# Moving the refinement of the q,k norms to GpSimd, spreading the feed-forward over one more unit, and reordering the copies and score matmuls of a pipelined transformer kernel

**Trace summary.** One profiled execution on the slowest core, in us unless ns is written; L12 is line 12 of the kernel. 1 busy time (PEld: TensorE's weight loads), 2 busy tenths in 40 slices (PEclk: granted clock), 3 DMA queues, 4 the chain that ended last, 5 costly groups with the idle time before them and its releaser, 6 DMA issues.

```text
span 2690.8 us, 101304 instructions
## 1 busy us (share of the span) xinstructions
PE 2264.6 (84%) x38761; PEld 1665.3 (62%) x38761; DVE 2084.2 (77%) x6272; ACT 1441.8 (54%) x3309; POOL 1277.7 (47%) x1346
## 2 busy tenths in 40 slices
PE   5888888873888888888988888888888898888885
PEld 3766767762665666666656666666666666666663
DVE  4666666654988888888888888888888888888883
ACT  1222222221566666666666666666666666666664
POOL 3000000002655655656556556565565655655652
PEclk9555555555999999999999999999999999999997
DMA  1000000002100011000110001100011000110000
GB/s 65 3 3 3 3 3 3 2 2 86 30 26 21 22 31 51 23 22 23 54 29 20 24 20 55 28 24 24 20 52 32 20 24 20 32 30 22 20 24 20
DMA packets 44965, 68.48 MB, mean 25 GB/s; under 512 B 14804, under 2 KB 22668, under 8 KB 43664
## 3 DMA queue, kind: packets, MB, share of 16 engines
q1 hardware_dynamic: 43648, 65.42, 7.9%
q10 hardware_dynamic: 1168, 1.06, 0.1%
HBM read 21.37 MB, written 1.05 MB: 8 GB/s over the span
## 4 chain that ended last, share of the span: by engine, by line
DVE 41%; issue 18%; ACT 11%; PE 2%; ACTq 1%; DVEq 1%; POOL 1%; SPq 0%; DMA 0%; POOLq 0%
DVE t_nt L1153 5%; DVE t_ss L1132 5%; DVE t_ssub L1165 5%; DVE t_smax L1161 5%; DVE t_cosp L1139 4%; ACT t_sq L978 4%; DVE t_sinp L1145 4%; DVE t_sinp L1144 4%; DVE t_nt L1151 2%; DVE t_xs L1109 2%; ACT L1069 2%; DVE t_ss L1142 2%; ACT t_fa L1033 1%; ACT t_fg L1033 1%; DVE t_nv L1190 1%
## 5 line engine op out<-in xcount | busy, mean ns | idle before, releaser
L1256 POOL TENSOR_TENSOR t_cosp<-t_cosp,t_sinp 128x512 f32<-128x512 f32 x384 | 487.3, 1269 | 514.4 <-DVE t_sinp L1145 514.4
L1262 POOL TENSOR_TENSOR t_qkn<-t_cosp,t_rn 128x512 f32<-128x512 f32 x384 | 392.4, 1043 | 96.6 <-DVE t_rn L1155 96.6
L1132 DVE TENSOR_REDUCE t_ss<-t_sq 128x8 f32<-128x512 f32 x384 | 261.2, 680 | 217.0 <-ACT t_sq L978 208.8
L785 PE MATMUL p_qk<-t_wqkv,t_xs 128*128 (+1 forms) x768 | 372.4, 608 | 49.2 <-DVE t_xs L1109 29.4
L1007 ACT ACTIVATE t_prob<-t_ssub 128x512 f32<-128x512 f32 x192 | 121.0, 630 | 447.4 <-DVE t_ssub L1165 447.4
L538 POOL TENSOR_TENSOR hs<-h,halves 128x8 f32 (+1 forms) x256 | 53.8, 210 | 547.2 <-DVE h L434 547.2
L288 PEld LDWEIGHTS p_gates<-hp,whp 128*128 128x128 bf16 x6144 | 197.3, 105 | 161.5 <-DVE hp L432 121.9
L288 PE MATMUL p_gates<-hp,whp 128*128 128x8 bf16 x6144 | 211.4, 169 | 94.3 <-DVE hp L432 82.1
L1285 POOL TENSOR_TENSOR t_prob<-t_prob,t_pinv 128x512 f32<-128x512 f32 x192 | 200.4, 1044 | 182.3 <-DVE t_pinv L1174 182.3
L1139 DVE TENSOR_TENSOR t_cosp<-p_qk,t_tab 128x512 f32<-128x512 f32 x384 | 261.0, 680 | 0.0
L785 PEld LDWEIGHTS p_qk<-t_wqkv,t_xs 128*128 128x128 f32 x768 | 144.8, 194 | 172.6 <-issue 157.8
(11 more groups left out here) (174 smaller groups left out, 5210.0 us busy)
## 6 DMA issues: line engine op xcount, KB each, us to landing
t_vp<-t_vn SPq DMA_DIRECT2D x192, 192.0 KB, 2.4
t_wqkv<-in_wqkv SPq DMA_DIRECT2D x6, 1536.0 KB, 7.7
t_vp<-t_vn SPq DMA_DIRECT2D x192, 32.0 KB, 2.0
t_wo<-in_wo SPq DMA_DIRECT2D x6, 512.0 KB, 3.7
t_w<-in_w SPq DMA_DIRECT2D x6, 342.0 KB, 3.3
w<-in_e_w SPq DMA_DIRECT2D x2, 1024.0 KB
t_w<-in_w SPq DMA_DIRECT2D x6, 171.0 KB
xT<-in_xT SPq DMA_DIRECT2D x4, 256.0 KB, 6.4
```

The costliest lines, as they stand in the source:

```text
L785: pe.matmul(p_qk[j][:], xs[:, j * 128:(j + 1) * 128], wqkv[:, bass.ds(base, QK)], start=True, stop=True).then_inc(qk_mm, 1)
L1132: return dve.tensor_reduce(ss[:, j, :], sq[:, j, :].rearrange("p (h d) -> p h d", d=HD), AX.X, ALU.add)
L1256: pool.tensor_tensor(cosp[:, j, :], cosp[:, j, :], sinp[:, j, :], ALU.add).then_inc(add_ok, 1)
L1262: pool.tensor_tensor(qkn[:, j, :].rearrange("p (h d) -> p h d", d=HD), cosp[:, j, :].rearrange("p (h d) -> p h d", d=HD), rn[:, j, :].unsq ...
```

**Old kernel.**

- median of 3 runs: 2691.63 us (2691.36 to 2694.03)
- the profiled execution: its time, its span: 2692.66 us, 2690.8 us
- busy over the span: PE, DVE, ACT, POOL: 84%, 77%, 54%, 47%
- busy from 1000 to 2640 us: PE, DVE, ACT, POOL: 1429.26, 1378.75, 1050.27, 983.30 us of 1640
- granted TensorE clock from 1000 to 2640 us: 0.98
- steps in these 1640 us (runs of L1109): 40, so 41.0 us each
- chain that ended last, by engine: DVE 41%, issue 18%, ACT 11%, PE 2%, POOL 1%
- one step, rotate to rotate: g = 3, 0, 1, 2: 11.69, 9.43, 10.96, 8.80 us
- table loads around GELU (L1068, L1069), GELU itself: 1283, 1283, 845 ns

**Task.**

```python
def attn_layer(x, Wqkv, qs, ksc, Wo):
    q, k, v = heads(jnp.split(x @ Wqkv, 3, -1))
    q = l2norm(q) * qs; k = l2norm(k) * ksc          # per head, over 64 elements
    q = q * cos * scale + rotate_half(q) * sin * scale
    k = k * cos / scale + rotate_half(k) * sin / scale
    sim = mask(einsum('bhwie,bhwje->bhwij', q, k of two windows) * 8.0)
    out = softmax(sim) @ v of two windows
    return merge_heads(out) @ Wo
def ffn_layer(x, g, bln, W1, b1, W2, b2):
    xn = (x - mu) / jnp.sqrt(var + 1e-05) * g + bln
    a, gate = jnp.split(xn @ W1 + b1, 2, -1)
    return a * jax.nn.gelu(gate, approximate=False) @ W2 + b2
for i in range(DEPTH):
    x = attn_layer(shift_tokens(x), ...) + x
    x = ffn_layer(shift_tokens(x), ...) + x
```

**Change tried.** The Newton step of the norms leaves VectorE (`norms` is deleted) and becomes four operations on GpSimd between the additions and the scaling; the factor -0.5 goes into the clamp of `ss`, and Ln is scaled by -2 to match. The variance's Ln and Exp move from g = 0 to g = 1, layer norm and the first two thirds of the up projection from g = 1 to g = 2, the last third from g = 2 to g = 3, GELU from the end of g = 3 to the middle of g = 0 (ahead of the Ln and Exp of the norms), the down projection, its product on GpSimd and its residual from g = 0 to g = 1. The layer norm's inverse deviation, spread over both tiles of `rotate`, is all placed in the first. `shift_in` goes behind the softmax, and the score matmuls alternate between the two row halves.

```diff
 # TensorE: banks and waits of project, turn, mean and up follow the new units
-                for par in range(2):
-                    rows = slice(64 * par, 64 * par + 64)
-                    for hp in range(2):
-                        for r in range(2):
-                            for q in range(4):
...
+                for hp in range(2):
+                    for r in range(2):
+                        col = (hp * 2 + r) * 2 * WIN
+                        for q in range(4):
+                            t = (4 * (q // 2) + 2 * r + q % 2) * WIN
+                            for par in range(2):
+                                rows = slice(64 * par, 64 * par + 64)
                                 last = pe.matmul(p_s[q * WIN:(q + 1) * WIN, par, col:col + 2 * WIN],
...
-                if g == 1 and live(n - 2):
+                if g == 2 and live(n - 2):
                     pe.wait_ge(xn_ok, n - 1)
...
                     up(n - 2, 0, p_v)
                     q_out(n, g)
-                    pe.wait_ge(var_ok, n - 1)
                     up(n - 2, 1, p_a)
-                if g == 2 and live(n - 2):
-                    q_out(n, g)
-                    pe.wait_ge(up_ok, FCH * (n - 2) + 2)
-                    up(n - 2, 2, p_a)
+                if g == 3 and live(n - 2):
+                    v_out(n, g)
+                    pe.wait_ge(up_ok, FCH * (n - 2) + 1)
+                    up(n - 2, 2, p_v)
...
             def down(n, g):
-                if g == 0 and live(n - 3):
+                if g == 1 and live(n - 3):
...
 # ScalarE
-                act.activation(lns[:], ss[:], ACT.Ln, scale=RS * RS).then_inc(ln_ok, 1)
+                act.activation(lns[:], ss[:], ACT.Ln, scale=-2.0).then_inc(ln_ok, 1)
...
                     act.activation(var[:], p_a[:, 0:T], ACT.Identity, bias=ln_bias[:]).then_inc(var_ok, 1)
+                if g == 1 and live(n - 2):
+                    m = n - 2
                     act.wait_ge(var_ok, m + 1)
...
             def gelu(n, g):
-                if g == 3 and live(n - 2):
-                    act.wait_ge(up_ok, FCH * (n - 1))
+                if g == 0 and live(n - 3):
+                    act.wait_ge(up_ok, FCH * (n - 2))
...
                 feed_forward(n, g)
-                normalised(n, g)
+                gelu(n, g)
                 if has(n, g, 0):
                     inverse_norms(n, g)
+                normalised(n, g)
...
-                up_out(n, g, 1, 1, p_a)
-                up_out(n, g, 2, 2, p_a)
-                gelu(n, g)
+                up_out(n, g, 2, 0, p_v)
+                up_out(n, g, 2, 1, p_a)
+                up_out(n, g, 3, 2, p_v)
...
 # VectorE
                     if j == 0 and has(n, g, 1):
-                        dve.wait_ge(er_ok, u)
+                        dve.wait_ge(rn_ok, u)
...
-                    inverse_deviation(n, g, 2 * j)
+                    if j == 0:
+                        inverse_deviation(n, g, 0)
+                        inverse_deviation(n, g, 1)
...
-                        dve.tensor_scalar(ss[:], ss[:], 1e-24, None, ALU.max).then_inc(ss_ok, 1)
-                    inverse_deviation(n, g, 2 * j + 1)
+                        dve.tensor_scalar(ss[:], ss[:], 1e-24, -0.5 * RS * RS, ALU.max, ALU.mult).then_inc(ss_ok, 1)
+                    if j == 0:
+                        inverse_deviation(n, g, 2)
...
-            def norms(n, g):
-
-                u = 4 * n + g
-                dve.wait_ge(er_ok, u + 1)
-                dve.scalar_tensor_tensor(nt[:], ers[:], RS * RS, ers[:], ALU.mult, ALU.mult).then_inc(n_ch, 1)
-                dve.wait_ge(n_ch, 3 * u + 2)
-                dve.scalar_tensor_tensor(nt[:], nt[:], -0.5, ss[:], ALU.mult, ALU.mult).then_inc(n_ch, 1)
-                dve.wait_ge(n_ch, 3 * u + 3)
-                dve.scalar_tensor_tensor(rn[:], nt[:], 1.5, ers[:], ALU.add, ALU.mult).then_inc(rn_ok, 1)
...
             def inverse_deviation(n, g, k):
-                if g == 1 and live(n - 2):
+                if g == 2 and live(n - 2):
...
             def ffn_residual(n, g):
-                if g == 0 and live(n - 3):
+                if g == 1 and live(n - 3):
...
+                if has(n, g, 1):
+                    softmax(n, g)
                 if g == 3 and live(n + 1):
                     dve.wait_ge(v_mm, 4 * n + 4)
                     shift_in(n + 1)
-                if has(n, g, 0):
-                    norms(n, g)
-                if has(n, g, 1):
-                    softmax(n, g)
...
 # GpSimd, in normalised(), between the additions and the scaling
+                pool.wait_ge(er_ok, u + 1)
+                pool.tensor_tensor(nt[:], ers[:], ers[:], ALU.mult).then_inc(nt_ch, 1)
+                pool.wait_ge(nt_ch, 3 * u + 1)
+                pool.tensor_tensor(nt[:], nt[:], ss[:], ALU.mult).then_inc(nt_ch, 1)
+                pool.wait_ge(nt_ch, 3 * u + 2)
+                pool.tensor_tensor(nt[:], nt[:], three_halves[:], ALU.add).then_inc(nt_ch, 1)
+                pool.wait_ge(nt_ch, 3 * u + 3)
+                pool.tensor_tensor(rn[:], nt[:], ers[:], ALU.mult).then_inc(rn_ok, 1)
                 pool.wait_ge(rn_ok, u + 1)
...
-                if g == 0 and live(n - 3):
+                if g == 1 and live(n - 3):
                     m = n - 3
                     pool.wait_ge(gelu_ok, m + 1)
```

More of the change, by code:

```diff
@@ L592, in transformer @@
         nt = sb("t_nt", [128, TILES, 2 * GH])
+        three_halves = sb("t_three_halves", [128, TILES, 2 * GH])
         rn = sb("t_rn", [128, TILES, 2 * GH])
@@ L634, in transformer @@
         vp_ok = [sem(f"vp_ok{g}") for g in range(GROUPS)]
-        rot_ok, ss_ok, ln_ok, er_ok, n_ch, rn_ok = (
-            sem("rot_ok"), sem("ss_ok"), sem("ln_ok"), sem("er_ok"), sem("n_ch"), sem("rn_ok"))
+        rot_ok, ss_ch, ss_ok, ln_ok, er_ok, nt_ch, rn_ok = (
+            sem("rot_ok"), sem("ss_ch"), sem("ss_ok"), sem("ln_ok"), sem("er_ok"), sem("nt_ch"), sem("rn_ok"))
         add_ok, qkn_ok = sem("add_ok"), sem("qkn_ok")
@@ L790, in project @@
                     pe.wait_ge(v_ok, 4 * n + g)
-                    if g == 2 and live(n - 2):
+                    if g == 3 and live(n - 2):
                         pe.wait_ge(up_ok, FCH * (n - 2) + 1)
-                    if g == 1 and live(n - 3):
+                    if g == 0 and live(n - 3):
+                        pe.wait_ge(up_ok, FCH * (n - 2))
+                    if g == 2 and live(n - 3):
                         pe.wait_ge(ffn_ok, n - 2)
@@ L810, in turn @@
                     pe.wait_ge(var_ok, n - 1)
-                if g == 2 and live(n - 2):
+                if g == 3 and live(n - 2):
                     pe.wait_ge(up_ok, FCH * (n - 2) + 2)
-                if g == 3 and live(n - 2):
-                    pe.wait_ge(up_ok, FCH * (n - 2) + 3)
                 pe.wait_ge(qkn_ok, (u + 1) * TILES)
@@ L871, in scores @@
                     pe.matmul(p_s[:, par, :], identb[:], mask[:], start=True, stop=False, skip_group_check=True)
-                for par in range(2):
-                    rows = slice(64 * par, 64 * par + 64)
-                    for hp in range(2):
-                        for r in range(2):
-                            for q in range(4):
-                                col = (hp * 2 + r) * 2 * WIN
-                                t = (4 * (q // 2) + 2 * r + q % 2) * WIN
+                for hp in range(2):
[5 more added lines that the diff above has]
+                                rows = slice(64 * par, 64 * par + 64)
                                 last = pe.matmul(p_s[q * WIN:(q + 1) * WIN, par, col:col + 2 * WIN],
@@ L921, in feed_forward @@
                     v_out(n, g)
+                    if live(n - 3):
+                        pe.wait_ge(ffn_ok, n - 2)
                     up(n - 2, 0, p_v)
                     q_out(n, g)
-                    pe.wait_ge(var_ok, n - 1)
                     up(n - 2, 1, p_a)
-                if g == 2 and live(n - 2):
-                    q_out(n, g)
-                    pe.wait_ge(up_ok, FCH * (n - 2) + 2)
-                    up(n - 2, 2, p_a)
+                if g == 3 and live(n - 2):
+                    v_out(n, g)
+                    pe.wait_ge(up_ok, FCH * (n - 2) + 1)
+                    up(n - 2, 2, p_v)
             def mean(n, g):
@@ L935, in mean @@
                     if live(n - 2):
-                        pe.wait_ge(up_ok, FCH * (n - 1))
+                        pe.wait_ge(up_ok, FCH * (n - 2) + 2)
                     pe.matmul(p_a[:, 0:T], ones[:], xf[:], start=True, stop=True).then_inc(mu_mm, 1)
             def down(n, g):
-                if g == 0 and live(n - 3):
+                if g == 1 and live(n - 3):
                     pe.wait_ge(fh_ok, n - 2)
@@ L1078, in unit @@
                 feed_forward(n, g)
-                normalised(n, g)
+                gelu(n, g)
                 if has(n, g, 0):
                     inverse_norms(n, g)
+                normalised(n, g)
                 if has(n, g, 2):
```

(25 more changed lines are left out.)

**Outcome.** The edit saved 2.9% of the run time.

The changed kernel takes 2615.18 us (2611.93 to 2616.42, 4 runs) against 2691.49 us (2691.24 to 2694.03, 4 runs): ratio 0.9713, 95% interval 0.9696 to 0.9729. It is 76 us faster; 126 us were forecast.

The account below looks back on a forecast made before the run. VectorE was taken as the bound, then a GpSimd loop of 8.5 us a plain unit. Steps of 37.6 against 41.0 us gave 163 us over 48 steps; two thirds to four fifths of it: 2565 us, 2500 to 2650.

Parts of the forecast that it names:

- a loop over GpSimd: Plain unit: rotate, second addition, four small GpSimd operations, two scalings, next rotate in series; 8.5 us against 8.80 before.
- the terms given (3.9, 1.27, 1.1 and 2.1): Plain unit, in us: rotate 3.9, second addition 1.27, four small GpSimd operations 1.1, two scalings 2.1.
- VectorE's 4.5 us a step of waiting for squares: VectorE's wait for squares, 180.5 us in 40 steps before the change; most of it was to be removed.
- The four small operations cost 1.1 us: Newton step on GpSimd between addition and scaling: 1.1 us for all four, including their waits on one another.
- The slower side: GpSimd's small operations cost 0.6 us each, GELU delays norms further, units grow over 1 us: about 2720 us; slower 0.10.
- g = 1 about 9.0, g = 2 about 10.2, g = 3 about 8.8 us: Unit times after: in g = 1 the down projection precedes the scores; in g = 2 the inverse deviation lengthens rotate.
- g = 0 about 9.6 us: Unit g = 0 after the change: GELU delays the norms' Exp, about 9.6 us.
- the step of 37.6: Forecast time of one step of four units after the change, 37.6 us against 41.0.
- the forecast 3.4 us: GELU and its two table loads take 3.4 us; before, they stood ahead of the next unit's squares.
- A step before takes 41.0 us: Step time of the kernel before, 41.0 us, from which the forecast gain of 3.4 us a step was counted.
- A third to a fifth was taken off the gain: Only two thirds to four fifths of 163 us over 48 steps was taken: TensorE nearly full, misfits between units likely.
- Alternating score rows can only help: Score matmuls on TensorE: alternating the row halves can only help; no size given.

**Why the prediction was right on the direction and too high on the gain.**

The main cause of the measured gain is that the Newton step of the norms left VectorE. Alone, in the kernel before, that move gave 2643.22 us, ratio 0.981 (0.9794 to 0.9827), so 51 us against the 76 of the whole change. All the rest of the change without it gave 2828.89 us, ratio 1.0498. Together they gave 0.9713. So the parts do not add up. With the step already on GpSimd, the rest (GELU, feed-forward, copies of x and score order together) takes 2.7 us out of g = 3 (11.70 to 8.97 us) and puts 2.6 into g = 0 (8.72 to 11.34); no run moved GELU by itself. With the step on VectorE, the rest brings two waits. VectorE stands still 4.55 us a step for the norms' Exp behind GELU, with the softmax behind it (g = 0 took 12.23 us). And TensorE waits 2.30 us for the copies of x, after which the granted clock was 0.50 instead of 1.00, its lower level of 1.2 GHz, and the projection took 3.60 us instead of 1.88.

Point by point:

- *VectorE bounds the kernel, and most of what it is freed of cannot be used, as a loop over GpSimd takes over.* Right. VectorE's work fell by 260 us, the time by 76. In the unit g = 3 after the change the loop reads: rotate from 1794.63 to 1798.58, second addition 1798.71 to 1799.93, four small operations until 1801.12, scalings until 1803.16, which is 8.53 us; 8.5 were forecast, though the terms given (3.9, 1.27, 1.1 and 2.1) add up to 8.4. The unit itself took 8.97 us, as the squares came last there; the other three ended on GpSimd's scaling. With the Newton step cut to one operation the kernel took 2584.52 us (ratio 0.9591), 31 us less than the changed kernel, where the loop alone would have given 105 to 155: g = 0 lost 0.89 us, three operations of 0.30, but g = 1 and g = 2 lost only 0.44 and 0.54, where the squares then came last, and g = 3 grew by 1.23. So the loop is the limit, but the next one lies only half a microsecond below it.
- *Most of VectorE's 4.5 us a step of waiting for squares goes.* Right for the squares: 0.8 us a step are left. But 4.1 us a step of waiting for GpSimd's scaling took their place.
- *The four small operations cost 1.1 us.* Right: 1799.93 to 1801.12 is 1.19 us. The slower side, at 0.6 us each, needed twice that.
- *g = 1 about 9.0, g = 2 about 10.2, g = 3 about 8.8 us.* Close: 9.23, 10.25 and 8.97. For g = 2 the reason held too: the inverse deviation makes rotate 5.52 us long, and VectorE then waits for the scaling. For g = 1 the number was partly luck. The down projection ahead of the scores did make VectorE wait 0.95 us, but the unit ended on GpSimd's scaling; it is longer than g = 3's loop mainly since the clamp of the sums of squares on VectorE, which stands in that loop, took 0.79 us instead of 0.28.
- *g = 0 about 9.6 us, as GELU delays the norms' Exp.* This is the step that failed, by 1.74 us of the 2.19 us by which the step of 37.6 was missed (39.79 in the trace). The delay was named and undersized. GELU and its loads take the forecast 3.4 us, but they started 3.92 us after rotate, behind the copies of queries and keys, and GpSimd stood still for 2.57 us. With GELU behind the Exp, one exchange of two lines on ScalarE, g = 0 measured 9.86 us and the kernel 2561.79 us (ratio 0.9509), close to the 2565 us forecast for the change.
- *The late start.* The forecast had not looked at what the later copy of x does to g = 0. With the copies put back ahead of the softmax, TensorE projects earlier, GELU starts about 0.5 us earlier, g = 0 is 10.88 us and the kernel took 2602.39 us (ratio 0.9654, against 0.9713).
- *A step before takes 41.0 us.* Too low: 40 copies fell into 1640 us, but those are 39.6 steps; the mean was 41.45.
- *A third to a fifth was taken off the gain because TensorE is nearly full and units may not fit.* The discount pointed the right way, but TensorE was the wrong reason: it did not hold the kernel at 39.74 us a step, as the same TensorE work went at 38.52 with GELU behind the Exp. Its work, put at 34.6 us a step, was 35.6 in the traced step before and 35.0 after. The misfit that came was the one in g = 0.
- *Alternating score rows can only help.* The scores went from 0.99 to 0.86 us a unit; on the whole kernel no difference could be told (ratio 0.9729 with the old order, 0.9713 with the new, overlapping intervals).

**What to carry to other kernels.**

When work leaves the busiest engine, write down the loop of dependences that the unit then has, with durations, for each unit that differs from the plain one; the sum of busy times says only what could be won. Before a long operation goes into the middle of an in-order queue, look at which short one behind it the loop waits for, and put that one first. Test the parts of a change alone and left out: here one part was worth 51 us alone, and the others were a loss of 135 us without it.

**What was not expected of the hardware.**

- A VectorE operation on SBUF can take as long as the GpSimd operation beside it. The second copy of x, 64x255, took 0.29 us beside GpSimd's short Newton operations, 1.29 beside its addition and 1.04 beside its scaling. In the changed kernel with the Newton step back on VectorE, the same 128x16 multiplication took 0.17 us in the unit in which GpSimd was waiting and 1.27 in the next, beside GpSimd's addition. The products that read PSUM kept their 0.68 us beside the same addition. The Trainium skill, page "SBUF — State Buffer", section "SBUF: two separate sides", says that VectorE and GpSimd share one pair of ports under an exclusive lock, for VectorE operations in a two-port mode or, against a GpSimd operation that reads SBUF, with two SBUF inputs; the trace agrees, with 0.17 against 1.27 us.
- So a shorter chain can cost time: with the Newton step cut to one operation, the scaling moved 0.9 us forward into the copy, which took 1.04 us instead of 0.29. That is 0.75 of the 1.23 us by which g = 3 grew (8.97 to 10.20 us).
- The pair of table loads around GELU stood back to back with it: 1.28, 0.84 and 1.28 us, and the next Ln 0.01 us later. The Trainium skill, page "ScalarE: Activation LUTs", section "What ACT_TABLE_LOAD costs", has about 1283 ns for a load and about 1380 ns of drain with each switch; the 1283 ns agree, a drain does not show in these rows, and the 3.45 us from the first load to the Ln are what counts here.
